# Product with the values ahead of the transposes in each attention step

## The chip, the cores and the metric

The kernel runs on one core of a Trainium2 chip. The metric is the device time of one execution in microseconds (us), from the timed runs; beside them stands one profiled execution, whose trace is read here. TensorE (PE) does the matrix products and the transposes, VectorE (DVE), ScalarE (ACT) and GpSimd (POOL) the work on their results, and SyncE (SP) issues most transfers. Each engine works through its own instructions in order, and they wait for one another by semaphores.

## The reference

Input is a batch of 8 images of 32 x 32 tokens with 384 channels in fp32. The first block is a windowed-attention transformer block; the second is a spectral mixing block (a Fourier transform over all axes, small block-diagonal products on the kept half of the spectrum, a soft threshold and the transform back). Only the attention is touched here:

```
xn = layer_norm(x)                       # then padded and cut into 14x14 windows, 9 per image
q, k, v = split(xn @ qkv_w + qkv_b)      # 12 heads of 32 channels
attn = (q*scale) @ k.T + rel_h + rel_w   # per window and head: 196 x 196
attn = softmax(attn)
out  = attn @ v                          # back to the image
x    = x + out @ proj_w + proj_b
x    = x + fc2(gelu(fc1(layer_norm(x))))
```

## The kernel before

The kernel has three parts, one after the other: `attention_block`, `mlp_and_forward` (the MLP and the first transform) and `spectral_mix`. The change is in the first.

Attention is cut into units. A unit is one group of four heads (of the three groups) and up to 98 queries of an image (half a window), or the small windows at the right, the bottom and the corner of the image. A group has 11 units (8 full, then right, bottom, corner), an image 33, and the batch of 8 images 264. The units run as a software pipeline in 264 steps. Every engine has its own loop over the steps, and `body(j, q)` in it is what the engine does in step q, in this order. The order is written out by hand; nothing plans it.

- TensorE in step q: `scores(q+2)` (query times key, line 823), `transposes(q)` (the normalised probabilities, lines 844 and 848), `product(q-1)` (transposed probabilities times values, line 872), then the tasks that lie beside step q.
- ScalarE: `exps(q+2)` (four activations with their sums, line 473), then its part of the tasks.
- VectorE: `inverse(q+1)` (one over the sums, line 562), `maxima(q+2)` (line 556), `transposed(q)` (the copy of the transposes out of PSUM, line 574), `attended(q-1)` (the sum of the product and the bias of the values, into `attnT`, line 593), then its tasks.
- GpSimd: probabilities times the inverse sums for unit q (line 442).

The tasks beside the steps are other work of the same or a neighbouring image, spread over the 33 steps by hand in the lists `BESIDE`: "project" (the query, key and value products of the next group, lines 742, 749 and 756), "transpose" (the next image's normalised input, lines 719, 483 and 645), "out" (the output projection of the image before, lines 765 and 651), and three of VectorE alone. Steps 0 to 20 and 25 to 32 of an image carry products among their tasks in most places. Steps 21, 22 and 23 carry two transposes of the input each and nothing else, and step 24 one transpose and one output projection. The first image has no output projections beside it, the last image has neither projections of a next image nor transposes of its input.

These waits bear on the change. `scores(q+2)` waits until the exponentials of unit q are done (they read the same PSUM banks) and until `attended(q-2)` is done. `transposes(q)` waits for GpSimd's product of unit q and for the copy of unit q-1, which empties the two banks that all transposes use. `product(q-1)` waits for the copy of unit q-1, whose result it reads, and for the exponentials of unit q+1, because it writes into a part of a bank that they read. `transposed(q)` waits for the transposes of unit q and for `product(q-2)`, and `attended(q-1)` for `product(q-1)`. The tasks use two banks in turn, and each waits until the task two before has been emptied.

Of the kernel before, what the change touches and what calls it, by code (L numbers as in the profile page):

```python
# [72 lines left out]
def tokens(n):  # L73

    return CHUNKS[n][3] * CHUNKS[n][5]


def queries(u):

    _, _, chunks = UNITS[u]  # L80
    return SECOND + tokens(chunks[0]) if len(chunks) == 2 else tokens(chunks[0])


def key_chunks(n):

    return [m for m, c in enumerate(CHUNKS) if c[0] == CHUNKS[n][0]]
# [87 lines left out]
def task_bank(q, n):  # L174

    return 6 + (q // NU * len(ORDER) + ORDER.index((q % NU, n))) % 2
# [26 lines left out]
def attention_block(nc, x, w, x1):  # L203

    ctx = ExitStack()
    with ctx:
# [77 lines left out]
        def runs(j, image):  # L284

            if isinstance(j, int):
                return 0 <= 2 * j + image < B
            return True

        def left(j, q):  # L290

            return not isinstance(j, int) or j * PAIR + q < UNITS_ALL

        def beside(j, q):

            for n, (kind, ahead, g, k) in enumerate(BESIDE[q % NU]):
                image = q // NU + ahead
                if runs(j, image):
                    yield n, kind, 2 * j + image, image % 2, g, k
# [251 lines left out]
        def _(dve):  # L551
# [7 lines left out]
            def inverse(j, q):  # L559
                at, nq = j * PAIR + q, queries(q % NU)  # L560
                dve.wait_ge(exp_done, at + 1)
                nc.vector.reciprocal(rinv[0:nq, q % 3, :], rsum[0:nq, q % 3, :]).then_inc(rinv_ready, 1)  # L562

            def transposed(j, q):
                at, nq = j * PAIR + q, queries(q % NU)
                kind, _, chunks = UNITS[q % NU]
                dve.wait_ge(probT_done, at + 1)
                if not (isinstance(at, int) and at < 2):

                    dve.wait_ge(pv_done, at - 1)  # L570
                nk = tokens(chunks[0])
                parts = 4 if kind == "full" else 2
                src = ps[0:nk, 4:6, 0:parts * nq]
                nc.vector.tensor_copy(probT[0:nk, q % 2, :, 0:parts * nq], src).then_inc(probT_ready, 1)  # L574

            def attended(j, q):
                at = j * PAIR + q
                kind, g, chunks = UNITS[q % NU]
                dve.wait_ge(pv_done, at + 1)
                _, _, r0, nr, c0, ncol = CHUNKS[chunks[0]]  # L580
                grid = attnT[:, q // NU % 2, g, :].rearrange("p (h w) -> p h w", w=W)
                if kind == "right":
                    out = grid[:, 0:FULL * WS, c0:c0 + ncol].rearrange("p (s r) c -> p s r c", s=2)
                elif kind == "bottom":
                    out = grid[:, r0:r0 + nr, 0:FULL * WS].rearrange("p r (s c) -> p s r c", s=2)
                else:
                    out = grid[:, r0:r0 + nr, c0:c0 + ncol]
                if len(chunks) == 2:
                    src = ps[:, 2 * (q % 2), 2 * KEYS:2 * KEYS + 2 * APART].rearrange("p (s n) -> p s n", s=2)\
                        [:, :, 0:nr * ncol].rearrange("p s (r c) -> p s r c", c=ncol)  # L590
                else:
                    src = ps[:, 2 * (q % 2), 2 * KEYS:2 * KEYS + nr * ncol].rearrange("p (r c) -> p r c", c=ncol)
                nc.vector.tensor_scalar(out, src, vb[:, g:g + 1], None, ALU.add).then_inc(attn_ready, 1)  # L593
# [91 lines left out]
            def body(j, q):  # L685
                if left(j, q + 1):
                    inverse(j, q + 1)
                if left(j, q + 2):
                    maxima(j, q + 2)
                transposed(j, q)  # L690
                if not (isinstance(j, int) and j * PAIR + q < 1):
                    attended(j, q - 1)
                for n, kind, image, parity, g, k in beside(j, q):
                    if kind == "out":
                        projected(image, k, task_bank(q, n))
                    elif kind == "project":
                        out_of_projection(image, g, k, task_bank(q, n))
                    elif kind == "spread":
                        spread(image, k)
                    elif kind == "aggregate":  # L700
                        aggregate(image)
                    elif kind == "normalise":
                        normalise(image, k)
                    elif kind == "transpose":
                        low_part(image, k, task_bank(q, n))
# [7 lines left out]
        def _(pe):  # L713
# [116 lines left out]
            def transposes(j, q):  # L830
                at, nq = j * PAIR + q, queries(q % NU)
                kind, _, chunks = UNITS[q % NU]
                pe.wait_ge(prob_ready, at + 1)
                if isinstance(at, int) and at < 1:
                    pe.wait_ge(v_ready, len(VGROUPS))
                else:
                    pe.wait_ge(probT_ready, at)
                if kind != "full":
                    pe.sem_inc(pe_gate)
                for head in range(GH):  # L840
                    if kind == "full":
                        for k in range(2):
                            to = ((head % 2) * 2 + k) * KCH
                            last = nc.tensor.transpose(ps[0:KCH, 4 + head // 2, to:to + nq],  # L844
                                                       prob[0:nq, q % 3, head, k * KCH:(k + 1) * KCH], ident[0:nq, 0:nq])
                    else:
                        nk, to = tokens(chunks[0]), (head % 2) * nq
                        last = nc.tensor.transpose(ps[0:nk, 4 + head // 2, to:to + nq], prob[0:nq, q % 3, head, 0:nk],
                                                   ident[0:nq, 0:nq])
                last.then_inc(probT_done, 1)  # L850

            def product(j, q):
                at, nq = j * PAIR + q, queries(q % NU)
                kind, g, chunks = UNITS[q % NU]
                pe.wait_ge(probT_ready, at + 1)
                if q % NCH == 0:
                    pe.wait_ge(v_ready, ((2 * j + q // NU) * NG + g + 1) * len(VGROUPS))
                if left(j, q + 2):

                    pe.wait_ge(exp_done, at + 3)  # L860
                if kind != "full":
                    pe.sem_inc(pe_gate)
                values = v[:, ((2 * j + q // NU) * NG + g) % 2, :, :]
                for head in range(GH):
                    col = head * HD
                    for s, own in enumerate(chunks):
                        n, keys = tokens(own), key_chunks(own)
                        to = 2 * KEYS + APART * s
                        for k, chunk in enumerate(keys):
                            nk = tokens(chunk)  # L870
                            src = ((head % 2) * 2 + k) * KCH if kind == "full" else (head % 2) * nq + SECOND * s
                            last = nc.tensor.matmul(
                                ps[head * HD:(head + 1) * HD, 2 * (q % 2), to:to + n], values[0:nk, chunk, col:col + HD],
                                probT[0:nk, q % 2, head // 2, src:src + n], start=(k == 0), stop=(k == len(keys) - 1))
                last.then_inc(pv_done, 1)
# [36 lines left out]
            def body(j, q):  # L912
                if left(j, q + 2):
                    scores(j, q + 2)
                transposes(j, q)
                if not (isinstance(j, int) and j * PAIR + q < 1):
                    product(j, q - 1)
                for n, kind, image, parity, g, k in beside(j, q):
                    if kind == "out":
                        bank_free(j, q, n)  # L920
                        out(image, parity, k, task_bank(q, n))
                    elif kind == "project":
                        bank_free(j, q, n)
                        project(image, parity, g, k, task_bank(q, n))
                    elif kind == "transpose":
                        bank_free(j, q, n)
                        transpose(image, k, task_bank(q, n))
# [945 lines left out]
```

## Time and profile before

| what | value |
|---|---|
| timed runs | 2739.07, 2744.92, 2750.75 us; median 2744.92 us |
| the profiled execution's own time | 2742.77 us |
| its span, first to last instruction | 2741.0 us |
| attention / MLP and first transform / spectral part | about 0 to 1308 us / 1308 to 2205 us / 2205 us to the end |
| PE busy over the span | 2573.0 us (94%) |
| DVE, ACT, POOL busy | 1301.6 us (47%), 1182.1 us (43%), 686.8 us (25%) |
| mean granted clock of TensorE | 0.97 of full speed |

Busy time says how long an engine had an instruction in it, and for TensorE the ends of matmuls are modelled, so that stretches of products that follow one another count as busy throughout. The granted clock is given as a share of 2.4 GHz; the two levels are 1.00 (2.4 GHz) and 0.50 (1.2 GHz), and a mean between them is a mix over time.

### The profile page before, as it was taken

The page shows a single profiled execution, that of the slowest core. Times are in us where ns is not written, and L with a number is a line of the kernel's source. Part 1 is how long each engine was busy: PE and PEld are TensorE (multiplying, and loading weights), DVE is VectorE, ACT ScalarE, POOL GpSimd, SP SyncE. Part 2 cuts the span into 40 slices and gives each one's busy share as a digit, 9 for nine tenths or more (in the row PEclk, how much of TensorE's full clock was granted, in tenths as well). Part 3 has the DMA queues.
Part 4 walks back from the last instruction along what each step waited for, and adds up shares of the span by engine and source line. Part 5 has one row for each costly group of instructions (what it writes and reads, how often), then busy time and mean ns, then how long its engine had stood idle before and what let it go on. Part 6 is the DMA issues. An engine that isn't in the chain of part 4 may idle for free. (4 is left out here: it accounts for less than half of the span.)

```text
span 2741.0 us, 59894 instructions
## 1 busy us (share of the span) xinstructions
PE 2573.0 (94%) x23426; PEld 2021.6 (74%) x23426; DVE 1301.6 (47%) x2839; ACT 1182.1 (43%) x3575; POOL 686.8 (25%) x668
## 2 busy tenths in 40 slices
PE   5999999999999999998699999999999969999996
PEld 5767677776767677775588888889888957767763
DVE  5656656565766656555433333333333233333335
ACT  2545455554554445553433443343344314444440
POOL 0334333433433333333111111111111111111110
PEclk9989999999999999999899999999999979999998
DMA  6111222212222221211311111111111046553338
GB/s 161 47 48 43 66 63 58 76 38 74 56 71 64 69 59 49 61 41 56 122 44 58 35 37 46 55 34 37 46 55 35 29 126 155 145 137 101 79 86 301
DMA packets 133862, 202.96 MB, mean 74 GB/s; under 512 B 39140, under 2 KB 118372, under 8 KB 132308
## 3 DMA queue, kind: packets, MB, share of 16 engines
q1 hardware_dynamic: 111624, 169.60, 22.8%
q10 hardware_dynamic: 22032, 30.47, 3.1%
q8 instruction: 147, 2.41, 0.4%
q14 instruction: 59, 0.48, 0.1%
HBM read 98.55 MB, written 63.70 MB: 59 GB/s over the span
## 5 line engine op out<-in xcount | busy, mean ns | idle before, releaser
L473 ACT ACTIVATE prob<-ps,nmax 98x196 f32<-98x196 f32 (+2 forms) x1056 | 433.2, 421 | 527.9 <-DVE nmax L556 527.9
L442 POOL TENSOR_TENSOR prob<-prob,rinv 98x784 f32<-98x784 f32 (+2 forms) x264 | 394.3, 1493 | 786.0 <-DVE rinv L562 785.7
L556 DVE TENSOR_REDUCE nmax<-ps 98x4 f32<-98x784 f32 (+2 forms) x264 | 254.3, 964 | 160.5 <-PE ps L823 155.4
L823 PE MATMUL ps<-kaug,qaug 64*98 64x196 f32 (+2 forms) x2496 | 246.7, 350 | 43.9 <-DVE attnT L593 26.8
L1137 ACT ACTIVATE p_hid<-psp,p_fc1b 128x512 f32<-128x512 f32 x192 | 132.4, 690 | 343.6 <-PE psp L1248 230.2
L1246 PE MATMUL psp<-p_w_hi,p_hid_hi 128*128 128x384 f32 x768 | 266.5, 347 | 0.0
L1247 PE MATMUL psp<-p_w_lo,p_hid_hi 128*128 128x384 f32 x768 | 258.9, 337 | 0.0
L1248 PE MATMUL psp<-p_w_hi,p_hid_lo 128*128 128x384 f32 x768 | 258.8, 337 | 0.0
L1216 DVE TENSOR_TENSOR p_hid_lo<-p_hid,p_hid_hi 128x512 fp32r<-128x512 f32 x192 | 132.7, 691 | 234.3 <-ACT p_hid_hi L1141 234.2
L823 PEld LDWEIGHTS ps<-kaug,qaug 64*98 64x98 f32 (+2 forms) x2496 | 150.7, 150 | 122.1 <-issue 98.1
L1246 PE MATMUL psp<-p_xn_hi,p_w_hi 128*128 128x512 f32 x576 | 231.9, 403 | 6.6 <-DVE p_xn_lo L1177 6.6
L1247 PE MATMUL psp<-p_xn_lo,p_w_hi 128*128 128x512 f32 x576 | 230.4, 400 | 0.0
L1248 PE MATMUL psp<-p_xn_hi,p_w_lo 128*128 128x512 f32 x576 | 227.1, 394 | 0.0
L574 DVE COPY probT<-ps 98x784 f32<-98x784 f32 (+2 forms) x264 | 220.5, 835 | 5.4 <-PE ps L844 5.4
L473 ACT ACTIVATION_READ_ACCUMULATOR prob<-ps,nmax 98x1 f32 (+2 forms) x1056 | 212.5, 201 | 0.0
L844 PE MATMUL ps<-ident,prob 98*98 98x98 f32 x1536 | 176.4, 260 | 0.1
L844 PEld LDWEIGHTS ps<-ident,prob 98*98 98x98 f32 x1536 | 136.6, 131 | 53.8 <-issue 49.8
L1477 POOL TENSOR_TENSOR spec<-spec,o 112x256 f32<-112x256 f32 x68 | 49.3, 725 | 402.3 <-DVE o L1595 402.3
L1233 DVE TENSOR_TENSOR p_xt<-psp,p_xt 128x384 f32<-128x384 f32 x64 | 35.7, 557 | 240.7 <-PE psp L1248 240.7
L1108 ACT ACTIVATE p_xn<-psp,p_lnp 128x128 f32<-128x128 f32 x192 | 70.5, 461 | 180.3 <-PE psp L1256 180.3
L1246 PEld LDWEIGHTS psp<-p_w_hi,p_hid_hi 128*128 128x128 f32 x768 | 144.4, 188 | 3.0
L1247 PEld LDWEIGHTS psp<-p_w_lo,p_hid_hi 128*128 128x128 f32 x768 | 144.5, 188 | 2.9
(156 smaller groups left out, 4836.3 us busy)
## 6 DMA issues: line engine op xcount, KB each, us to landing
ztm<-z SPq DMA_DIRECT2D x68, 192.0 KB, 3.6
y<-yo ACTq DMA_DIRECT2D x17, 768.0 KB, 3.4
xr<-in_x SPq DMA_DIRECT2D x16, 768.0 KB, 4.8
qaug<-qst SPq DMA_DIRECT2D x96, 128.0 KB, 2.4
qaug<-wst SPq DMA_DIRECT2D x96, 128.0 KB, 2.3
x<-xr SPq DMA_DIRECT2D x16, 768.0 KB, 3.6
p_xt<-x SPq DMA_DIRECT2D x64, 192.0 KB, 3.0
x<-p_xt SPq DMA_DIRECT2D x64, 192.0 KB, 2.3
```

The costliest lines, as they stand in the source:

```text
L442: nc.gpsimd.tensor_tensor(pr, pr, rinv[0:nq, q % 3, :].unsqueeze(2).to_broadcast([nq, GH, KEYS]), ALU.mult).then_inc(prob_ready, 1)
L473: last = nc.scalar.activation(prob[0:nq, q % 3, head, :], ps[0:nq, 2 * (q % 2) + head % 2, (head // 2) * KEYS:(head // 2 + 1) * KEYS], ACT ...
L556: nc.vector.tensor_reduce(nmax[0:nq, q % 3, :].rearrange("p (a b) -> p a b", b=2), src, AX.X, ALU.max, negate=True).then_inc(max_ready, 1)
L574: nc.vector.tensor_copy(probT[0:nk, q % 2, :, 0:parts * nq], src).then_inc(probT_ready, 1)
L823: last = nc.tensor.matmul(ps[SECOND * s:SECOND * s + tokens(n), 2 * (q % 2) + head % 2, (head // 2) * KEYS:(head // 2 + 1) * KEYS], qaug[h ...
L844: last = nc.tensor.transpose(ps[0:KCH, 4 + head // 2, to:to + nq], prob[0:nq, q % 3, head, k * KCH:(k + 1) * KCH], ident[0:nq, 0:nq])
L1108: last = nc.scalar.activation(xn[:, c, n * P:(n + 1) * P], ps[:, 4 + n % 2, c * P:(c + 1) * P], ACT.Identity, bias=lnp[:, 1, c:c + 1], sca ...
L1137: nc.scalar.activation(hid[:, f % 2, :], ps[:, f % 2, :], ACT.Gelu, bias=fc1b[:, f:f + 1])\
L1216: nc.vector.tensor_tensor(hid_lo[:, f, :], hid[:, f % 2, :], hid_hi[:, f, :].bitcast(F32), ALU.subtract)\
L1246: nc.tensor.matmul(out, a_hi, b_hi, start=first, stop=False)
L1247: nc.tensor.matmul(out, a_hi, b_lo, start=False, stop=False)
L1248: return nc.tensor.matmul(out, a_lo, b_hi, start=False, stop=last)
```

## The change

In TensorE's step `product(q-1)` is issued ahead of `transposes(q)` and no longer behind it; in VectorE's step `attended(q-1)` is issued ahead of `transposed(q)`. Everything else stands where it stood: the same instructions, waits, buffers and tasks.

```
@@ VectorE
                 if left(j, q + 2):
                     maxima(j, q + 2)
-                transposed(j, q)
                 if not (isinstance(j, int) and j * PAIR + q < 1):
                     attended(j, q - 1)
+                transposed(j, q)
                 for n, kind, image, parity, g, k in beside(j, q):
@@ TensorE
                 if left(j, q + 2):
                     scores(j, q + 2)
-                transposes(j, q)
                 if not (isinstance(j, int) and j * PAIR + q < 1):
                     product(j, q - 1)
+                transposes(j, q)
                 for n, kind, image, parity, g, k in beside(j, q):
```

## Rows read from the trace of the kernel before

**Rows 1.** The page: the span, and the granted clock in 40 slices.

```profile
span 2741.0 us, 59894 instructions
...
PEclk9989999999999999999899999999999979999998
```

**Rows 2.** Waits of TensorE, 75 to 1292 us: total us, times, longest us.

```profile
PE ps L823 <- DVE attnT L593: 26.8, 32, 1.6
```

**Rows 3.** Timeline of a step with projections: start us, us, engine, line, [idle before].

```profile
600.27 0.91 PE L823 MATMUL ps<-kaug,qaug 64*98 64x196 f32 x8
...
601.11 0.88 PE L844 MATMUL ps<-ident,prob 98*98 98x98 f32 x8
...
601.92 0.57 PE L872 MATMUL ps<-probT,v 98*32 98x98 f32 x16
...
602.23 0.42 ACT L473 ACTIVATE prob<-ps,nmax 98x196 f32<-98x196 f32 x1 [2.71 <-DVE nmax L556]
...
602.41 0.97 PE L756 MATMUL ps<-xT_hi,w_hi 128*128 128x512 f32 x3
```

**Rows 4.** Timeline of steps 22 to 24 of the third image.

```profile
478.11 0.91 PE L823 MATMUL ps<-kaug,qaug 64*98 64x196 f32 x8 [0.34 <-DVE attnT L593]
...
480.22 0.84 PE L719 MATMUL ps<-ident,xin 98*128 98x98 f32 x6 [0.22 <-DVE xT_lo L645]
...
481.40 0.96 DVE L574 COPY probT<-ps 98x784 f32<-98x784 f32 x1
...
482.28 0.22 DVE L593 TENSOR_SCALAR attnT<-ps,vb 128x16 f32<-128x16 f32 x1
...
482.65 0.91 PE L823 MATMUL ps<-kaug,qaug 64*98 64x196 f32 x8 [1.58 <-DVE attnT L593]
...
483.13 0.73 ACT L483 ACTIVATE xT_hi<-ps 128x294 fp32r<-128x294 f32 x2
...
486.62 0.91 PE L823 MATMUL ps<-kaug,qaug 64*98 64x196 f32 x8 [1.07 <-DVE attnT L593]
...
487.01 0.77 ACT L483 ACTIVATE xT_hi<-ps 128x294 fp32r<-128x294 f32 x2
...
488.77 0.55 PE L719 MATMUL ps<-ident,xin 128*128 128x128 f32 x3
```

**Rows 5.** Stretches of 17 us, steps 22 on: us, busy us by engine, granted clock, DMA.

```profile
167.40:184.40 17.00, 15.20 (x127) 10.95 (x124) 11.29 (x22) 9.01 (x38) 9.77 (x8) 0.60 0.21 65
324.00:341.00 17.00, 15.13 (x118) 10.30 (x118) 10.69 (x20) 7.69 (x33) 9.15 (x8) 0.70 0.20 64
481.10:498.10 17.00, 14.38 (x143) 11.04 (x144) 10.89 (x23) 10.71 (x41) 10.91 (x9) 1.00 0.20 63
634.00:651.00 17.00, 15.46 (x111) 10.59 (x111) 9.92 (x20) 7.25 (x30) 8.09 (x7) 0.60 0.17 56
...
1254.00:1271.00 17.00, 13.66 (x134) 9.54 (x134) 10.55 (x19) 7.45 (x35) 10.94 (x9) 0.80 0.01 2
```

**Rows 6.** The same three steps of the third and the fourth image, columns as there.

```profile
478.11:491.18 13.07, 10.20 (x109) 7.15 (x109) 8.62 (x18) 8.44 (x38) 7.34 (x6) 1.00 0.40 131
631.00:648.96 17.96, 16.16 (x110) 10.96 (x110) 9.60 (x19) 9.04 (x38) 7.35 (x6) 0.62 0.28 98
```

**Rows 7.** Timeline of step 0 of the fourth image.

```profile
534.04 0.91 PE L823 MATMUL ps<-kaug,qaug 64*98 64x196 f32 x8 [0.33 <-DVE attnT L593]
...
534.88 0.88 PE L844 MATMUL ps<-ident,prob 98*98 98x98 f32 x8
535.33 0.18 DVE L562 RECIPROCAL rinv<-rsum 98x4 f32<-98x4 f32 x1 [0.65 <-ACT prob L473]
```

**Rows 8.** Timeline of step 26 of the last image, with no tasks beside it.

```profile
1268.53 0.91 PE L823 MATMUL ps<-kaug,qaug 64*98 64x196 f32 x8 [0.97 <-DVE attnT L593]
...
1269.48 0.97 DVE L556 TENSOR_REDUCE nmax<-ps 98x4 f32<-98x784 f32 x1 [0.22 <-PE ps L823]
...
1271.70 0.91 PE L823 MATMUL ps<-kaug,qaug 64*98 64x196 f32 x8 [0.96 <-DVE attnT L593]
```

More of the change, by code:

```diff
@@ L689, in body @@
                     maxima(j, q + 2)
-                transposed(j, q)
                 if not (isinstance(j, int) and j * PAIR + q < 1):
                     attended(j, q - 1)
+                transposed(j, q)
                 for n, kind, image, parity, g, k in beside(j, q):
@@ L914, in body @@
                     scores(j, q + 2)
-                transposes(j, q)
                 if not (isinstance(j, int) and j * PAIR + q < 1):
                     product(j, q - 1)
+                transposes(j, q)
                 for n, kind, image, parity, g, k in beside(j, q):
```

## The prediction

> **What bounds the kernel now.** I read the page first, for the engines' shares and the clock, then the waits of TensorE in the attention part, then the timeline of a step with much beside it and of steps with little, and last the clock over the steps where TensorE waits.
>
> The page gives a span of 2741.0 us and a clock that is full in most of the slices, with a few at 8 and 9 [rows 1]. The change is in the attention, so what counts is what TensorE waits for there. The longest entry of its waits, 75 to 1292 us, is that of the scores for the sum into attnT (line 593): 32 times, 26.8 us in all, at most 1.6 us [rows 2]. Neither the transposes nor the product stand near the top: where they are today, they come late enough.
>
> A step with projections beside it shows why. Scores start at 600.27, transposes at 601.11, product at 601.92, the projection at 602.41. Each phase starts 0.07 to 0.08 us before the modelled end of the one before (600.27 + 0.91 against 601.11, 601.11 + 0.88 against 601.92, 601.92 + 0.57 against 602.41), so there is no gap. ScalarE had ended its exponentials 2.71 us before 602.23, at 599.52 [rows 3]. Here TensorE is the bound and nothing waits.
>
> In steps 22 to 24 it is another matter. TensorE ends the input transposes at 480.22 + 0.84 = 481.06 and then sits 1.58 us, until VectorE has done the copy (481.40, 0.96 us) and behind it the sum for the small corner unit (482.28, 0.22 us), and the scores start at 482.65. The same once more for 1.07 us before 486.62 [rows 4]. ScalarE and VectorE are the bound there: exponentials, the input's evacuation, its low part, the maxima, and the exponentials again. That loop takes 486.62 - 482.65 = 3.97 us a step.
>
> The second effect of these waits is larger than they are. There are eight such stretches, one an image. Over 17 us from step 22 on, the granted clock is 0.60 in the first, fourth and sixth image, 0.70 in the second, 0.80 in the last, and 1.00 in the third, fifth and seventh (the fourth stands for the sixth, the third for the fifth and seventh) [rows 5]. So in five of eight the clock falls to 1.2 GHz after the same wait of about 1.6 us. The price can be read off: the same three steps take 13.07 us at clock 1.00 and 17.96 us at 0.62 [rows 6]. The fall lasts (1 - 0.62) / 0.5 x 17.96 = 13.65 us and costs 4.89 us, 0.36 us for each us of it.
>
> **The change part by part.** The sum is made against the profiled execution's 2742.8 us (span and 1.8 us around it); the median of the timed runs, 2744.9, is 2.2 us more.
>
> *Instructions.* None is added or removed. Three seams between phases per step change partners. The trace does not show scores followed by product, nor transposes followed by tasks. The three seams of rows 3 are of three different pairs and equal within 0.01 us, so I take 0, and 264 x 0.01 = 2.6 us either way as ends.
>
> *The sum ahead of the copy.* The scores of step q+1 wait for the sum of step q. In a light step it no longer stands behind a copy of 0.96 us. In step 23 it could run at 481.40 to 481.62 rather than 482.28 to 482.50, and the scores would start at about 481.77, their 0.15 us after it as now. The wait of 1.58 becomes 0.7 us. The copy ends 0.2 to 0.3 us later; its reader, the product of the next step, is held longer by something else, the next item. The tasks of VectorE behind the two calls have the same work ahead of them as before.
>
> *The product ahead of the transposes.* It now meets its wait for the exponentials of unit q+1 some 0.8 us earlier. In a heavy step they are done 0.75 us before the scores even start [rows 3], so nothing changes. In step 23 the scores would end at 482.6 and the exponentials end at about 483.2 (ScalarE goes on to the next line at 483.13): a new wait of 0.6 us. Then product, transposes and input transposes follow to 485.3. In step 24 the scores come a copy earlier, at 486.62 - 0.96 = 485.7 (0.4 us wait), end at 486.5, and the product waits for the exponentials until about 487.1 (0.6 us; ScalarE goes on at 487.01). Its tasks start about 488.5, now 488.77 [rows 4]. So the two waits of 2.65 us become four of 0.4 to 0.7 us, and by itself the stretch gains only 0.25 us, since ScalarE and VectorE set its pace as before: 7 x 0.25 = 1.8 us.
>
> *Step 0 of an image.* Here it loses. The transposes follow the scores at 534.88, but the exponentials that the product needs end at about 535.3 (VectorE's reciprocal, at 535.33, had waited 0.65 us for them) [rows 7]. Today the transposes run in that time; then the product must wait until 535.4, and transposes and the heavy projections behind it start 0.5 us later. Seven images: +3.6 us.
>
> *The last image's steps without tasks.* There the maxima wait 0.22 us for scores that themselves waited 0.97 us for the sum, and a step takes 3.17 us [rows 8]. With the sum early, VectorE goes from the reciprocal to the maxima at once: 4 such steps x 0.22 = 0.9 us gained.
>
> The schedule alone is then -1.8 + 3.6 - 0.9, about +1 us. Ends: -26.8 us if every wait for the sum went for nothing [rows 2], and +12 us if the 0.5 us of step 0 were paid three times an image, after each corner unit.
>
> *The clock.* In these stretches the clock fell behind the wait of 1.58 us, five times of eight; behind the 1.07 us at 486.62 and the 0.97 us of the last image it did not [rows 4, 5, 8]. After the change the longest wait in the eight stretches is about 0.7 us, with scores and a product between two of them. The falls of rows 5 last 2 x 17 us x (1 - clock): 13.6 us three times, 10.2 and 6.8 us, 57.8 us in all, and at 0.36 us each they cost 20.7 us. That is the most the clock gives back here. With none left: 2742.8 - 20.7 + 1 = 2723 us. With one left, 2728 us. I take 2726 us, between the two.
>
> A rule of the Trainium skill speaks against that. TensorE: Matmul & The Clock Gate, Part 4, says that transposes on TensorE do not count toward keeping the clock up. The change puts the step's transposes next to the input's, so by that rule the stretches would get worse, and the time would be that of rival D below. The trace agrees in part: from 479.02 to 482.65 the third image, too, has only transposes, a 16-wide product and idling, and its clock stays at 1.00 [rows 4, 6].
>
> **The rivals.**
> *B, the falls become rarer but stay.* Waits of 0.7 and 0.6 us lie within 2 us of one another, and their sum of about 2.3 us in two steps is near today's 2.65. If two or three falls of 13.6 us remain: 2733 to 2738 us. For it: the clock answered differently to one and the same wait in eight images, so the margin is narrow. Against: no fall behind a wait of about 1 us.
> *C, the wait only moves.* The product waits where the scores waited, the clock falls as often as now, and only the +1 us of the schedule stays: 2744 us. For it: the pace of ScalarE and VectorE is untouched. Against: the scores come 0.9 us earlier in step 23, so the stretch without a product of any size shrinks from 3.6 us (479.02 to 482.65) to under 3 us [rows 4].
> *D, slower: the clock falls in all eight stretches.* Transposes of the step and of the input now form one piece of about 1.5 us with a wait at either end, and that falls in the third, fifth and seventh image too. Eight falls of 13.6 us are 109 us against 57.8; 51 us more x 0.36 = 18 us: 2762 us. It decides from the point where such a piece with 0.6 us of idling on each side brings the clock down. Against: the third, fifth and seventh image hold just such a piece and 1.58 us of idling without it.
>
> **How the numbers follow.** A 0.50, B 0.23, C 0.16, D 0.07, the rest 0.04 for something unseen. The prediction is A's, 2726 us, its own range 2719 to 2732. The range of 2719 to 2747 us leaves out D and the outermost of the unknown; the lower end is no fall left and 2.6 us from the seams and 1 us more. A difference under 0.5% (13.7 us) is about what cannot be told from no change here: below 2731 us is faster, above 2759 us slower. A lies below 2731 but for an edge, and a little of B may join it: 0.53 faster. B's and C's most: 0.40 the same. D: 0.07 slower.
>
> **What would show it.** Right: the scores' wait for attnT (line 593) falls from 26.8 us to under 10; new waits of 0.5 to 0.6 us stand before the product (line 872), released by the exponentials (line 473), in steps 0, 22, 23 and 24; step 0's projections start 0.5 us later after its scores; the clock is 1.00 in at least six of the eight stretches of rows 5, and three steps as in rows 6 take about 13 us everywhere. Wrong: the clock is as low there as before or lower (C, D), steps with projections show a gap at a seam, or the product waits in steps with projections.

## The result and the profile after

The changed kernel takes 2703.83 us (median of five runs, 2701.05 to 2709.03) against 2744.92 us; the ratio is 0.9855, with a 95% interval of 0.9841 to 0.9868. It is 41 us or 1.5% faster. The forecast was 2726 us and the range 2719 to 2747: the sign was right, and the gain was a little more than twice what was forecast, 15 us outside the range.

The page of the changed kernel answers to [rows 1]: span, then the granted clock in 40 slices.

```profile
span 2701.0 us, 59894 instructions
...
PEclk9999999999999999999899999999999979999998
```

The span is 40 us shorter at the same number of instructions. The output projections that end the attention start 38 us earlier than before (1254.0 us, before 1292.1); the other 2 us lie behind the attention, which the change does not touch. A 9 in this row stands for 90% or more; the one 8 in the attention's slices (the third) is gone.

Waits of TensorE in the attention, answering to [rows 2]: total us, times, longest.

```profile
PE ps L872 <- ACT prob L473: 16.9, 27, 2.0
PE ps L823 <- DVE attnT L593: 10.8, 27, 0.9
PE ps L872 <- issue: 8.5, 15, 0.6
```

The scores' wait for the sum fell from 26.8 to 10.8 us, and the product (line 872) has new waits of 16.9 and 8.5 us. TensorE does not wait less: these rows make 36 us where the one of [rows 2] made 27, and all its waits in the attention together are about 49 us where they were 45. The gain cannot lie in their sum.

Step 15 of the fourth image, TensorE alone, to be set against the step in [rows 3], with the same kind of projection:

```profile
584.33 0.91 PE L823 MATMUL ps<-kaug,qaug 64*98 64x196 f32 x8
585.17 0.57 PE L872 MATMUL ps<-probT,v 98*32 98x98 f32 x16
585.67 0.88 PE L844 MATMUL ps<-ident,prob 98*98 98x98 f32 x8
586.33 0.94 PE L756 MATMUL ps<-xT_hi,w_hi 128*128 128x512 f32 x3
...
588.61 0.41 PE L823 MATMUL ps<-kaug,qaug 64*98 64x196 f32 x2
```

From scores to scores it is 4.28 us; before it was 4.45 us, as in the step from 600.27 to 604.72. Nothing waits in either. Scores to product take 0.84 us, as scores to transposes did, and product to transposes 0.50 us, as product to projection did. But transposes to projection take 0.66 us where transposes to product took 0.81: the projection starts 0.22 us before the modelled end of the transposes (585.67 + 0.88 against 586.33), no longer 0.07.

Steps 23 and 24 of the fourth image, to be set against [rows 4]:

```profile
618.13 0.91 PE L823 MATMUL ps<-kaug,qaug 64*98 64x196 f32 x8 [0.62 <-DVE attnT L593]
...
619.48 0.74 ACT L483 ACTIVATE xT_hi<-ps 128x294 fp32r<-128x294 f32 x2
619.75 0.57 PE L872 MATMUL ps<-probT,v 98*32 98x98 f32 x16 [0.71 <-ACT prob L473]
...
622.10 0.91 PE L823 MATMUL ps<-kaug,qaug 64*98 64x196 f32 x8 [0.42 <-DVE attnT L593]
...
623.64 0.57 PE L872 MATMUL ps<-probT,v 98*32 98x98 f32 x16 [0.63 <-ACT prob L473]
```

The waits of 1.58 and 1.07 us have become four of 0.62, 0.71, 0.42 and 0.63 us, and the pace is still 622.10 - 618.13 = 3.97 us. The product also waits 0.33 us in step 18 of seven images (0.70 us in the last), a step with much work beside it. The clock over 17 us from step 22 on, as in [rows 5], of the first, third, fifth and seventh image (the others are 1.00):

```profile
166.00:183.00 17.00, 14.69 (x159) 12.03 (x157) 11.42 (x24) 10.59 (x41) 11.30 (x9) 0.90 0.21 63
...
465.80:482.80 17.00, 14.53 (x156) 11.30 (x158) 11.37 (x25) 10.47 (x41) 11.29 (x9) 1.00 0.21 65
...
766.70:783.70 17.00, 15.58 (x147) 12.39 (x144) 11.31 (x24) 10.10 (x41) 11.31 (x9) 0.90 0.20 64
...
1067.40:1084.40 17.00, 16.97 (x136) 13.31 (x137) 12.43 (x25) 8.85 (x39) 9.82 (x8) 0.70 0.02 6
```

Three falls are left, 3.4 + 3.4 + 10.2 = 17 us in all, of 57.8 us in five.

Where the time went, from the starts of the scores in both traces, step by step and summed (without the very first step, which is 1.3 us longer, and the last three, which have no scores behind them):

| steps of an image | before to after, us, all images |
|---|---|
| 21 to 25 (the light stretch) | -22.1 |
| 0 | +3.5 |
| 17, 18 and 20 | -1.6 |
| all others | -19.6 |

The last line is the one that was not forecast. It is not a few stalls: in the images from the second to the seventh some twelve steps each are shorter by 0.17 us, alike to 0.02 us, and two or three more by about 0.15 us. The steps whose tasks begin with the 32 x 32 products of line 742 are not shorter at all (step 12 of the fourth image: 4.06 us before and after).

### The profile page after: what moved, and what is told of

Its sections match the earlier page's. It is cut to its first block and busy times, and to the rows that moved or that the text cites. A ratio compares the mean times of both kernels' runs of the same rounds, so it can differ in the third digit from the quotient of the medians.

```text
span 2701.0 us, 59894 instructions
## 1 busy us (share of the span) xinstructions
PE 2529.2 (94%) x23426; PEld 2010.7 (74%) x23426; DVE 1311.1 (49%) x2839; ACT 1177.7 (44%) x3575; POOL 686.3 (25%) x668
## 5 line engine op out<-in xcount | busy, mean ns | idle before, releaser
L823 PE MATMUL ps<-kaug,qaug 64*98 64x196 f32 (+2 forms) x2496 | 244.6, 348 | 22.8 <-DVE attnT L593 10.8
L872 PEld LDWEIGHTS ps<-probT,v 98*32 98x32 f32 (+2 forms) x4032 | 86.4, 109 | 101.6 <-issue 78.6
L872 PE MATMUL ps<-probT,v 98*32 98x98 f32 (+2 forms) x4032 | 136.6, 245 | 26.7 <-ACT prob L473 16.9
L844 PEld LDWEIGHTS ps<-ident,prob 98*98 98x98 f32 x1536 | 134.0, 130 | 26.8 <-issue 0.7
```

The costliest lines, as they stand in the source:

```text
L823: last = nc.tensor.matmul(ps[SECOND * s:SECOND * s + tokens(n), 2 * (q % 2) + head % 2, (head // 2) * KEYS:(head // 2 + 1) * KEYS], qaug[h ...
L872: last = nc.tensor.matmul(ps[head * HD:(head + 1) * HD, 2 * (q % 2), to:to + n], values[0:nk, chunk, col:col + HD], probT[0:nk, q % 2, hea ...
```

## Experiments

Two theories of that line were to be told apart. Theory S: the seam into the tasks (the place where the tasks follow the phase of products ahead of them) costs less, because the phase ahead of it no longer has narrow weights. Theory W: the early sum takes waits away that the list does not show well. All runs below have the median beside that of the kernel before on the same chip, 2744.95 us for the first four and 2741.84 us for the last four.

**TensorE's order alone.**

```
 VectorE: as before    transposed(j, q), attended(j, q - 1)
 TensorE: as changed   product(j, q - 1), transposes(j, q)
```

> Only TensorE's two calls are swapped; VectorE keeps the copy ahead of the sum. Theory S (seams): in a step with full-width tasks the gain sits at the seam into the tasks, since the product with its 32-column weights is no longer the phase ahead of them. Then the 0.15 to 0.18 us that such steps gained in the changed kernel stay, about 20 us in all; the sum comes later than ever in the light steps (behind a copy that waits for later transposes), so waits of the scores and falls of the clock stay or grow: 2720 to 2735 us. Theory W (waits): the gain comes from the sum being early for the scores; then it is gone here: 2744 us or more, and steps with projections take 4.45 us as before.

Measured: 2746.77 us, ratio 1.0015 (1.0002 to 1.0027). Its longest waits, and the seam into a projection:

```profile
PE ps L823 <- DVE attnT L593: 37.6, 58, 1.6
PE ps L823 <- issue: 21.6, 27, 3.2
```

```profile
595.32 0.88 PE L844 MATMUL ps<-ident,prob 98*98 98x98 f32 x8
595.98 0.95 PE L756 MATMUL ps<-xT_hi,w_hi 128*128 128x512 f32 x3
```

The seam is there in full: 0.66 us from transposes to projection, and such steps take 4.27 us, not 4.45. So the 0.17 us belongs to TensorE's order and needs nothing of VectorE. But the time as a whole was 12 us over what S gave, and by itself would speak for W: the sum now stands behind a copy that itself comes later, and the scores wait 37.6 us for it, in 58 places. Step 3 of the fourth image takes 3.60 us, before 3.18; steps 3, 7, 17 and 27 lose 12.8 us over all images. The late sum was mis-sized, and by it this half of the change gains nothing.

**VectorE's order alone.**

```
 VectorE: as changed   attended(j, q - 1), transposed(j, q)
 TensorE: as before    transposes(j, q), product(j, q - 1)
```

> Only VectorE's two calls are swapped; TensorE keeps the transposes ahead of the product. Theory S: steps with projections still take 4.45 us from scores to scores, none of the 20 us of the seams is gained; the wait of the scores for the sum shrinks somewhat in the light steps, which can remove some falls of the clock: 2730 to 2745 us. Theory W: most of the gain is here, 2705 to 2720 us.

Measured: 2717.07 us, ratio 0.9911 (0.9888 to 0.9933).

```profile
PE ps L823 <- DVE attnT L593: 19.9, 37, 1.1
```

The last image's stretch, as in [rows 5], and the end of the attention:

```profile
1227.00:1244.00 17.00, 14.33 (x174) 10.21 (x174) 11.96 (x23) 9.97 (x47) 11.60 (x10) 1.00 0.12 43
1255.00:1265.00 10.00, 7.53 (x79) 4.45 (x78) 4.38 (x12) 1.70 (x8) 2.97 (x2) 0.83 0.11 40
```

Steps with projections take 4.45 us, so no seam is gained, as S has it. The scores still wait 19.9 us. Yet the run is 28 us faster, below S's 2730 and within W's range, so the time alone would mislead: of its 28.7 us by steps, 25.6 lie in steps 21 to 25. The clock is 1.00 in all eight light stretches; it falls for 3.4 us only behind the last of them, at 1258 us. Most of the 25.6 us is the clock's part (57.8 us of falls at 0.36 each are 20.7 us), and that is larger here than in the changed kernel.

**A narrow and a wide product at the seam.** The changed kernel with one more small product at the end of each step's transposes; its result is not used.

```
+ last = nc.tensor.matmul(ps[0:32, 5, 400:432], ident[0:32, 0:32], ident[0:32, 0:32], ...)   # narrow
+ last = nc.tensor.matmul(ps[:, 5, 400:432], ident[:, :], ident[:, 0:32], ...)               # wide
  last.then_inc(probT_done, 1)
```

> The changed kernel with one more small product at the end of each step's transposes, 32 rows by 32 columns of weights, 32 columns moving, into an unused piece of the transposes' bank. Theory S: the phase ahead of the tasks ends in 32-column weights again, so the first full-width task starts 0.15 us or more after the last of these starts, and the small product itself starts only when the transposes have drained: 0.25 to 0.35 us more per step with full-width tasks, 2750 to 2780 us. If the width of the weights is of no account (it is the number of instructions ahead of the seam, or the semaphores that the step waits for): the seam stays at about 0.03 us and the step grows by the two instructions alone, under 0.1 us: 2705 to 2730 us.

> As the run with the narrow product, but with weights of 128 rows by 128 columns, 32 columns moving. Theory S: full-width weights on either side, so no draining at either seam; the task's first product starts within 0.1 us of the last of these, and a step grows by the two instructions alone, 0.1 to 0.15 us: 2720 to 2740 us, at least 20 us under the narrow one. If any further instruction there brings the gap back, it is as slow as the narrow one.

Measured: 2763.79 us for the narrow one (ratio 1.0075, 1.0053 to 1.0098), within S's range; 2750.01 us for the wide one (1.0022, 1.0006 to 1.0039), above its range and 14 us under the narrow one where at least 20 were expected. The added product is line 850. Narrow:

```profile
595.98 0.88 PE L844 MATMUL ps<-ident,prob 98*98 98x98 f32 x8
596.79 0.24 PE L850 MATMUL ps<-ident 32*32 32x32 f32 x2
596.96 0.97 PE L756 MATMUL ps<-xT_hi,w_hi 128*128 128x512 f32 x3
```

Wide:

```profile
607.04 0.88 PE L844 MATMUL ps<-ident,prob 98*98 98x98 f32 x8
607.76 0.33 PE L850 MATMUL ps<-ident 128*128 128x32 f32 x2
607.93 0.95 PE L756 MATMUL ps<-xT_hi,w_hi 128*128 128x512 f32 x3
```

Starts against modelled ends: with the narrow product both seams overlap by 0.07 us (596.86 against 596.79, 597.03 against 596.96); with the wide one by 0.16 us (607.92 against 607.76, 608.09 against 607.93). The overlap thus follows the shape of the weights on the two sides: 98 x 98 and 128 x 128 count alike here, and 32 x 32 differs from both. The number of instructions is the same in both runs, and TensorE's waits in the attention make 38 us in both. Where the tasks themselves have 32 x 32 weights, the wide product is the dearer one:

| fourth image, us from scores to scores | changed | with narrow | with wide |
|---|---|---|---|
| step 14, tasks with 128 x 128 weights (line 756) | 4.27 | 4.63 (+0.36) | 4.51 (+0.24) |
| step 12, tasks with 32 x 32 weights (line 742) | 4.06 | 4.10 (+0.04) | 4.22 (+0.16) |

The narrow product is dear beside wide tasks, where it adds two changes of shape, and nearly free beside narrow ones, where it adds none: 0.36 - 0.04 = 0.32 us for two changes. The wide one adds no change beside either and costs 0.24 and 0.16 us. That decides for S: what costs is the change from one shape of weights to another. The wide product's own cost was mis-sized (0.16 to 0.24 us, expected 0.10 to 0.15). The clock also fell in three light stretches of its profiled execution, 34 us in all, against 10 us in one stretch of the narrow run's. Both help to put its time 10 us above its range; how much each does was not measured.

**Idle time filled, for the clock.** The kernel before, with products that compute nothing used, run while the scores wait for the sum.

```
+ for _ in range({24: 1, 25: 6, 26: 4}.get(q % NU, 0)):
+     nc.tensor.matmul(ps[:, 2 * (q % 2) + 1, 2 * KEYS:512], ident[:, :], ident[:, 0:512 - 2 * KEYS], ...)
  pe.wait_ge(attn_ready, at - 3)
```

Here q is the unit whose scores come next; units 24 to 26 are scored in steps 22 to 24.

> The kernel before, with idle time of TensorE filled: in steps 22, 23 and 24 of each image 1, 6 and 4 products of the unit matrix with itself (112 columns, into an unused piece of a scores bank) stand between the scores' wait for the exponentials and their wait for the sum, so that they run while the scores wait. They compute nothing that is used. If the falls of the clock in the light stretches come from TensorE idling there, they go, and nothing else of the schedule moves: the clock is 1.00 in the stretches, the falls' price of about 20 us (0.36 us for each of 57.8 us) comes back, 2724 to 2730 us. If the falls have another cause, or cost nothing since other work is the bound there: 2740 us or more.

Measured: 2724.64 us, ratio 0.9933 (0.9911 to 0.9955). The three steps of [rows 6] in the fourth image, and the first image's stretch of [rows 5]:

```profile
623.07:636.15 13.08, 12.46 (x158) 9.90 (x157) 9.03 (x22) 7.08 (x30) 6.39 (x5) 1.00 0.42 126
...
164.40:181.40 17.00, 15.06 (x188) 11.76 (x191) 11.88 (x27) 9.19 (x39) 9.08 (x8) 1.00 0.20 63
```

With eleven more products in them the three steps take 13.08 us instead of 17.96, the 13.07 us of the image without a fall, and the clock is 1.00 in all eight stretches. No step outside 21 to 25 moved by as much as 1 us over all images, and the time lies in the expected range. So the falls came from what TensorE did in that idle time, and their price is 17 us in the timed runs (2741.84 - 2724.64), 20 us by steps. The added products ended the idling and also raised the share of products among the transposes; this run does not tell which of the two counted.

**The low part put off.** The changed kernel, with VectorE's low part of the input transposes of steps 21 to 23 moved into the next step, behind its maxima.

```
  maxima(j, q + 2)
+ if j * PAIR + q > 0 and (q - 1) % NU in LATER:          # LATER = (21, 22, 23)
+     ... low_part(image, k, task_bank((q - 1) % PAIR, n))   # the transposes of step q-1
```

> The changed kernel, with VectorE's low part of the input transposes of steps 21, 22 and 23 put off into the next step, behind its maxima. If the light steps are bound by the loop of exponentials, evacuation, low part, maxima (3.97 us a step), the maxima no longer wait for the evacuation, the loop shrinks to exponentials, reciprocal and maxima, 2.9 to 3.1 us a step, TensorE idles less and its clock does not fall there: 2684 to 2694 us. If the light steps are bound otherwise, by the product's wait for the exponentials alone: 2700 us or more.

Measured: 2694.06 us, ratio 0.9839 (0.9812 to 0.9865). Steps 22 and 23 of the fourth image (its lines stand a little lower: 828 is the scores, 484 the evacuation, 557 the maxima, 646 the low part):

```profile
614.00 0.73 ACT L484 ACTIVATE xT_hi<-ps 128x294 fp32r<-128x294 f32 x2
...
614.25 0.94 DVE L557 TENSOR_REDUCE nmax<-ps 98x4 f32<-98x784 f32 x1
...
615.11 0.82 DVE L646 TENSOR_TENSOR xT_lo<-ps,xT_hi 128x294 fp32r<-128x294 f32 x2
...
616.39 0.91 PE L828 MATMUL ps<-kaug,qaug 64*98 64x196 f32 x8
...
619.56 0.91 PE L828 MATMUL ps<-kaug,qaug 64*98 64x196 f32 x8
```

The maxima run beside the evacuation, and step 23 takes 3.17 us instead of 3.97 (2.9 to 3.1 were expected). The time is at the upper edge of its range of 2684 to 2694 us. The loop of ScalarE and VectorE was what held the light steps; the product's wait was not.

**The order by steps, without and with the low part put off.** TensorE keeps the transposes first in five steps where the product would wait for the exponentials.

```
+ OLD = (0, 18, 22, 23, 24)
+ if q % NU in OLD:
+     transposes(j, q)
  product(j, q - 1)
+ if q % NU not in OLD:
+     transposes(j, q)
```

> The changed kernel, but TensorE keeps the transposes ahead of the product in steps 0, 18, 22, 23 and 24, where the product waits for the exponentials; VectorE has the sum ahead of the copy everywhere. If the two gains add up (the seams from TensorE's order in the steps with full-width tasks, the clock and the waits from VectorE's order), and the early product only costs in these five steps (0.46 us in step 0, 0.2 us in step 18, falls of the clock in the light ones): 2688 to 2697 us. If the gains of the early product in the light steps are needed too: 2704 us or more.

> Both of the two runs before together: the order by steps, and the low parts of steps 21 to 23 put off. If the two are independent: their gains against the changed kernel add up to 18 to 28 us less what both count of the clock, 2675 to 2686 us. If the early product is what the shorter loop needs in the light steps, it is no faster than the better of the two.

Measured: 2704.07 us without (ratio 0.9854, 0.9830 to 0.9878), and 2689.53 us with (0.9810, 0.9792 to 0.9828). Steps 22 to 24 of the third and the fourth image in the run without:

```profile
464.20:478.40 14.20, 13.15 (x109) 9.20 (x109) 9.36 (x19) 8.80 (x39) 7.37 (x7) 0.76 0.36 119
615.50:628.00 12.50, 10.58 (x109) 7.21 (x109) 8.62 (x18) 7.87 (x36) 6.93 (x7) 1.00 0.40 134
```

By steps it gains 2.8 us in step 0 and 2.7 us in steps 17, 18 and 20 against the changed kernel, about as was expected, but loses 4.3 us in steps 21 to 25, where the clock falls again in four of the eight stretches of this execution. So it missed its range of 2688 to 2697 us and came out at the other branch, 2704 us or more: the waits' length alone did not settle whether the clock falls. With the shorter loop no light stretch of the profiled execution has a fall, and the order by steps gains another 4.5 us on the run with the low part alone put off. That kernel is the fastest of all, 52 us or 1.9% under the one before and 12 to 14 us under the changed one; it missed its range by 3.5 us.

## Why the prediction was wrong

*What bounds the kernel.* Right in both kinds of step: TensorE in the steps with projections, ScalarE and VectorE in the light ones (3.97 us a step before and after, 3.17 once their loop was cut).

*Instructions (the seams): this step failed.* It read the three seams of [rows 3] as equal, took 0 for the new ones and 2.6 us as the ends. The three are equal because each is a change of shape: 64-row weights of the scores, 98-wide transposes, 32-column weights of the product, 128-wide projections. The new seam, transposes to projection, is the only one without such a change, since 98-wide and 128-wide count alike, and it is worth 0.15 to 0.18 us. Measured term: -19.6 us instead of 0, most of the 23 us that separate the forecast from the profiled execution's 2702.8 us. That the trace shows no transposes followed by tasks was not right either. A row of the kernel before showed a seam of this kind, behind the transposes of the input:

```profile
622.01 0.47 PE L719 MATMUL ps<-ident,xin 98*128 98x98 f32 x3
622.32 0.84 PE L765 MATMUL ps<-wproj,attnT 128*128 128x384 f32 x2
```

It overlaps by 0.16 us (622.48 against 622.32), twice what the three others do. The bound should have been read there: some twenty steps in each of eight images, by 0.09 us (0.16 - 0.07), about 14 us.

The Trainium skill, TensorEngine Tiling (Array Packing), Tiling Modes, has the rule: changing the tiling mode, and not just the tile, drains TensorE. The trace agrees, at 0.15 us a change here: the old order changes shape four times in a step with wide tasks, the new one three times. It was not weighed in the prediction.

*The sum ahead of the copy.* Right in mechanism and size in the light steps: waits of 0.7 and 0.4 us were worked out, 0.62 and 0.42 measured. All waits of the scores for the sum are 10.8 us, a little over the 10 that were named as a sign. Its worth was put too low in one respect: TensorE's order alone makes the sum later than ever and costs what the seams bring. TensorE's half needs VectorE's: alone they give 2746.8 and 2717.1 us, together 2703.8.

*The product ahead of the transposes.* Right in the light steps: new waits of 0.6 us were forecast and 0.71 and 0.63 measured, released by the exponentials. Missed: that nothing would change in a heavy step. In step 18 the product waits as well, and that step is 3.6 us longer over all images; step 17 is 4.4 us shorter.

*Step 0.* Right: +3.6 us forecast, +3.5 measured.

*The clock.* Right in direction and price: up to 20.7 us were worked out, and filling the idle time returned 17 to 20. The count of falls was too low: one at most was forecast, three shorter ones (17 us) are left, about 6 us at 0.36 each. Five of the eight stretches stay at 1.00, where at least six were named as a sign. Steps 21 to 25 gained 22.1 us all the same: the falls that went make about 15 of it (40.8 us at 0.36 each). The schedule adds to it: the third image, whose clock fell neither before nor after, gains 0.5 us there.

*The rivals.* D (transposes side by side let the clock fall everywhere) did not come: five of eight stretches stay at 1.00. B was nearest for the clock, C is refuted. No rival held a gain in the steps with projections, and so the lower end of the range lay 15 us above the measured time.

## What to carry to other kernels

When phases of products change partners, look at the shape of the weights on both sides of each seam, and price a seam by one of the same kind in the trace: equal seams prove nothing about a seam of another kind. Put phases of like shape next to one another; here one change of shape fewer per step was worth as much as all waits and the clock together. And ask of a short wait on TensorE what it does to the clock afterwards: 1.6 us of idling cost up to 4.9 us more.

## What was not expected of the hardware

A change of weight shape costs about 0.15 us, and a single product of 32 x 32 between two wide phases pays it at each side (+0.36 us a step, where the same beside 32 x 32 tasks costs 0.04 us). And the clock's answer to short idling is not a matter of the longest wait alone: with VectorE's order alone it stayed at 1.00 in all eight light stretches, in the order by steps it fell in four of eight. Yet the scores of step 23 wait 0.70 us in the first seven images of both runs, and where the clock did not fall steps 22 and 23 take 3.8 and 4.0 us in both. Why these two differ stays open; it was not tested.
